# A decoder layer on eight cores: small loads and the cum store move from SP's DMA queue to ACT's

## The chip, the cores and the metric

The kernel runs on 8 cores of one Trainium2 chip, one sequence of the batch on each core, with no traffic between cores. The time is the device time in microseconds of the slowest core. TensorE is called PE in the profile, VectorE DVE, ScalarE ACT, GpSimd POOL and SyncE SP.

## What is computed

The input is x, 8 sequences of 128 rows of 512, in float32. The layer is a Mamba-2 mixer, a cross attention and a feed-forward layer with LoRA, each with a residual, of which only the mixer matters here:

```python
proj = einsum('bsd,ed->bse', layernorm(x), in_proj_w)      # gate 8192, hs 8192, B 1024, C 1024, dt 128
hs, B, C = silu(causal_conv4(hBC))                         # 4 taps per channel, with a bias
dt = clip(softplus(dt + dt_bias), 0, 100)                  # 128 heads
A_cum = cumsum(dt * -exp(A_log))                           # over the 128 rows
L = exp(A_cum[l] - A_cum[s])  for s <= l, else 0           # one 128 x 128 matrix for each head
Y = (C B^T * L) (hs * dt) + hs * D
out = rmsnorm_by_group(Y * silu(gate)) * norm_w @ out_proj_w.T
```

## The kernel before

**Weights.** They come as chunks of 1 MB (128 rows of 8 KB, or somewhat less for the attention) into a ring of RING = 6 slots. SP issues the chunks in the order of the list CHUNKS: hs 0, B 0, C 0, hs 1, gate 0, hs 2, gate 1, hs 3, out 0 and so on. Chunk n + 6 waits until chunk n has been used. The later chunks are split into a high part (ACT or DVE) and a low part (POOL and DVE) ahead of their products; the first ones are used as they are.

**The start.** SP loads x, the weights of dt (wdt), dt_bias (dtb) and A_log (al), then chunk 0, then four parameter tables: conv bias (cb), D (dsk), norm_w (nw) and the conv taps (cw), then chunks 1 to 5. x is normalized and transposed; ACT makes its high part and a plain copy (`x_ready`). PE multiplies by wdt, ACT adds dtb (z), and a chain of 17 DVE operations ends in dt, the running sum cum and the part cum_l that is left when cum_h, a rounded copy made by ACT, is taken off.

**Decay logs.** For each head PE needs the differences of cum. It gets them from a product of ten rows: seg_l holds the values of cum (high and low) of four heads beside rows of ones, and seg_r holds the pattern of -1 beside those values in another layout. To bring cum into these layouts, SP stores cum_h and cum_l to a scratch tensor in DRAM, waits for both stores (s_cum), and loads them again: four DMAs for seg_l and four for seg_r, of which two bring the first quarter (s_seg) and two the rest (s_seg2). The pattern itself is written by ACT (`quad_rows`) and must be there first (s_quad).

**Order on ACT at the start.** quad_rows(0), x_ready(0), exp of al (waits for s_par0, which dtb and al raise), z, one exp, quad_rows(1), the rows of hs 0 (a copy from PSUM), first_tap of hs 0 (waits for s_par, which cb, dsk, nw and cw raise), cum_h, the rows and the first tap of B, dtT, the rows and the first tap of C, the first exp of decay logs. An engine runs its instructions in order, so each stands behind the one ahead of it.

**Order on PE at the start.** The dt product, hs 0's product, half of B's, the transposes of hs 0's rows, the other half of B's, the transpose of dt, half of C's, the transposes of B's rows, the rest of C's, half of hs 1's, the transposes of C's rows, the rest of hs 1's, and then the first decay logs, ahead of which PE waits for s_seg (the later wait, for s_seg2 at t = 0, is L1042).

Of the kernel before, what the change touches and what calls it, by code (L numbers as in the profile page):

```python
# [10 lines left out]
F32 = mybir.dt.float32  # L11
# [27 lines left out]
QUADS = NH // 4  # L39
SLOT = KT * CH  # L40
RING, HIGHS, LOWS = 6, 5, 3
DECAYS = 5
BURST = 4
DT_OPS, LN_OPS, POOL_CONSTANTS = 17, 3, 16
# [55 lines left out]
def chunk_cols(kind):  # L100
    return {"wk": KT * XW, "wv": KT * XW, "wq": KT * XW, "wo": XT * D, "lora": KT * 128 + D}.get(kind, SLOT)
# [9 lines left out]
def decoder_layer(nc, x_d, ctx_d, w_in, w_dt, conv_w, conv_b, dt_bias, a_log, d_skip, norm_w, w_out,  # L111
                  wk_d, wv_d, wq_d, wo_d, lora_d, lora_w, w_ffn, bias_d, out_d):
    cum_d = nc.dram_tensor("cum_scratch", (NH, 2, S), F32, kind="Internal").ap()

    with ExitStack() as ctx:
        def sb(name, shape, dt=F32):
            return ctx.enter_context(nc.sbuf_tensor(name, shape, dt))
# [4 lines left out]
        def sem(name):  # L122
            return ctx.enter_context(nc.semaphore(name))
# [27 lines left out]
        cw = sb("cw", [128, CONV_TILES, TAPS])  # L151
        cb = sb("cb", [128, CONV_TILES])
        dtb = sb("dtb", [128, 1])
        al = sb("al", [128, 1])
        ea = sb("ea", [128, 1])
        dsk = sb("dsk", [128, NH])
        nw = sb("nw", [128, INTER // 128])
# [5 lines left out]
        with ExitStack() as start:  # L163
            def sb0(name, shape, dt=F32):
                return start.enter_context(nc.sbuf_tensor(name, shape, dt))
            wdt = sb0("wdt", [128, KT, NH])
# [3 lines left out]
            p = sb0("p", [128, S])  # L170
            dt = sb0("dt", [128, S])
            cum = sb0("cum", [128, S])
            cum_h = sb0("cum_h", [128, S], F32R)
            cum_l = sb0("cum_l", [128, S], F32R)
            pattern = sb0("pattern", [128, 4])

        with ExitStack() as mixer:
# [18 lines left out]
            with ExitStack() as quads:  # L196
                seg_r = quads.enter_context(nc.sbuf_tensor("seg_r", [128, QUADS // 4, 4 * S], F32R))
                seg_l = quads.enter_context(nc.sbuf_tensor("seg_l", [128, QUADS // 4, S], F32R))
# [28 lines left out]
        s_x, s_ctx, s_par0, s_par, s_par2 = (sem(n + "_loaded") for n in ("x", "context", "dt_parameters", "parameters", "late_parameters"))  # L227
        s_wdt = sem("dt_weights_loaded")
# [5 lines left out]
        s_ln, s_lnr, s_xn, s_xnT, s_xT, s_xh, s_xl = sem("norm_chain"), sem("norm_root"), sem("normed"), sem("normed_transposed"), sem("x_ready"), sem("x_high"), sem("x_low")  # L234
        s_dtp, s_z, s_ea, s_exp0 = sem("dt_projected"), sem("dt_biased"), sem("a_exp"), sem("dt_exp")
        s_quad, s_dc, s_ch, s_dtt, s_dtT = sem("quad_rows"), sem("dt_chain"), sem("cum_hi"), sem("dt_transposed"), sem("dt_ready")
        s_cum, s_seg, s_seg2 = sem("cum_stored"), sem("first_seg_loaded"), sem("seg_loaded")
        s_pj = sem("projection_read")
        s_preT, s_tap, s_conv, s_silu = sem("rows_transposed"), sem("first_tap"), sem("tap_added"), sem("conv_silu")
        s_cb, s_cbm = sem("cb_product"), sem("cb_masked")  # L240
# [17 lines left out]
        def order(kind, i):  # L258
            return PROJECT.index((kind, i))
# [9 lines left out]
        def freed(kind, i):  # L269

            if (kind, i) not in SPLITS:
                return [(s_used, done(kind, i))]
            return [(s_low[who], SPLITS.index((kind, i)) + 1) for who in s_low]
# [50 lines left out]
        DT_CUM = DT_OPS - 2  # L324


        @block.sync
        def _(sp):
            def chunk(n):
                kind, i = CHUNKS[n]  # L330
                if n >= RING:
                    for done_, value in freed(*CHUNKS[n - RING]):
                        sp.wait_ge(done_, value)
                data = w_in[first[kind] + i] if kind in first else src[kind][i] if kind in src else whole[kind]
                sp.dma_start(ring[:, n % RING, 0:chunk_cols(kind)], data).then_inc(s_w[n % RING], 16)

            first = {"gate": 0, "hs": NB, "B": 2 * NB, "C": 2 * NB + NBC}
            src = {"out": w_out, "wq": wq_d, "wo": wo_d}
            whole = {"wk": wk_d, "wv": wv_d, "lora": lora_d, "ffn": w_ffn}
            sp.dma_start(res[:, :], x_d).then_inc(s_x, 16)  # L340
            sp.dma_start(wdt[:, :, :].rearrange("p k h -> p (k h)"), w_dt).then_inc(s_wdt, 16)
            for tile, value in ((dtb, dt_bias), (al, a_log)):
                sp.dma_start(tile[:, :], value).then_inc(s_par0, 16)
            chunk(0)
            for tile, value in ((cb, conv_b), (dsk, d_skip), (nw, norm_w)):
                sp.dma_start(tile[:, :], value).then_inc(s_par, 16)
            sp.dma_start(cw[:, :, :].rearrange("p t k -> p (t k)"), conv_w).then_inc(s_par, 16)
            for n in range(1, RING):
                chunk(n)

            sp.wait_ge(s_ch, 1)
            sp.dma_start(cum_d[:, 0, :], cum_h[:, :].bitcast(F32)).then_inc(s_cum, 16)
            sp.wait_ge(s_dc, DT_OPS)
            sp.dma_start(cum_d[:, 1, :], cum_l[:, :].bitcast(F32)).then_inc(s_cum, 16)
            chunk(RING)
            sp.wait_ge(s_cum, 32)
            sp.wait_ge(s_quad, 3)
            byquad = cum_d.rearrange("(k u j) r l -> k u j r l", k=4, j=4)
            for k in range(4):
                sp.dma_start(seg_l[32 * k + 2:32 * k + 10, :, :].bitcast(F32),  # L360
                             byquad[k].rearrange("u j r l -> (j r) u l")).then_inc(s_seg, 16)
            for us, done_ in ((slice(0, 1), s_seg), (slice(1, QUADS // 4), s_seg2)):
                for r in range(2):
                    sp.dma_start(seg_r[r:128:32, us, :].bitcast(F32).rearrange("k u (j l) -> k (u j) l", j=4),
                                 byquad[:, us, :, r, :].rearrange("k u j l -> k (u j) l")).then_inc(done_, 16)
            chunk(RING + 1)
            for n in range(RING + 2, len(CHUNKS)):
                chunk(n)
                if n == RING + 4:
                    sp.dma_start(cin[:, :], ctx_d).then_inc(s_ctx, 16)  # L370
                    sp.dma_start(lw[:, :], lora_w).then_inc(s_par2, 16)
            sp.wait_ge(s_res, NG)
            sp.dma_start(bias[:, :], bias_d).then_inc(s_bias, 16)
            sp.wait_ge(s_yo, 1)
            sp.dma_start(out_d, yo[:, :]).then_inc(s_end, 16)
            sp.wait_ge(s_end, 16)
# [87 lines left out]
        def _(act):  # L464
            def copy(dst, src, done, **kw):
                nc.scalar.activation(dst, src, ACT.Copy, **kw).then_inc(done, 1)  # L466
# [10 lines left out]
            def quad_rows(part):  # L477

                n = QUADS // 8
                copy(seg_r[:, part * n:(part + 1) * n, :].rearrange("p u (j l) -> p u j l", j=4),  # L480
                     pattern[:, :].unsqueeze(1).unsqueeze(3).broadcast_to([128, n, 4, S]), s_quad)

            act.wait_ge(s_pc, 12)
            quad_rows(0)
            x_ready(0)
# [7 lines left out]
            def rows(kind, i):  # L493

                n, u = order(kind, i), unit(kind, i)
                act.wait_ge(s_used, done(kind, i))
                if u >= 2:
                    act.wait_ge(s_preT, u - 1)
                copy(pre[:, u % 2], PJ[n % 2][:, :], s_pj)
# [46 lines left out]
                copy(dst, src[0:XD, :].rearrange("p (h s) -> p h s", s=S), s_kqTe)  # L546

            quad_rows(1)
            rows("hs", 0)
            act.wait_ge(s_par, 64)  # L550
            first_tap("hs", 0)
            act.wait_ge(s_dc, DT_CUM + 1)
            copy(cum_h[:, :], cum[:, :], s_ch)
            rows("B", 0)
            first_tap("B", 0)
            act.wait_ge(s_dtt, 1)
# [329 lines left out]
        def _(pe):  # L886
# [150 lines left out]
            for t in range(NB):  # L1037
                late = burst(t)
                if t:
                    g_transposed(t - 1)  # L1040
                if t == 0:
                    pe.wait_ge(s_seg2, 16 * 2)  # L1042
                for b in late[:1]:
                    decay_logs(b)
                if t == NB - 2:
                    pe.wait_ge(s_ctx, 16)
                    pe.wait_ge(s_hsTe, t + 1)
                    transposes(T1, pieces(cin, KT, 128), s_cinT)
                if t + 2 < NB:
                    project("hs", t + 2)  # L1050
                for b in late[1:2]:
                    decay_logs(b)
                mixed(t)
                if t + 2 < NB:
                    rows_transposed("hs", t + 2)
                if t == CB_AT:
                    multiply_bc(1)
                for b in late[2:3]:
                    decay_logs(b)
                for kind, i in extra(t):  # L1060
                    project(kind, i)
                if t:
                    out_product(t - 1)
                for b in late[3:]:
                    decay_logs(b)
                if t + 1 < NB:
                    hs_transposed(t + 1)
                    project("gate", t + 1)
                for kind, i in extra(t):
                    rows_transposed(kind, i)  # L1070
# [179 lines left out]
```

## Time and profile before

| | |
|---|---|
| median of 2 runs | 379.81 us (379.27 to 380.36) |
| profiled execution, device time | 372.98 us |
| profiled execution, span of the slowest core | 371.3 us (core 3) |
| spans of the eight cores | 361.7 to 371.3 us |
| busy share on core 3 | PE 88%, DVE 72%, ACT 54%, POOL 48% |
| moved by DMA on core 3 | 66.26 MB, 178 GB/s mean |

The span runs from the first to the last instruction of a core. The profiled execution took 1.7 us more than its span, and lies 1.8% below the median of the timed runs. Times of the trace below are microseconds from the start of the span of the core that is named.

### The profile page before, as it was taken

The numbers are of one execution on the slowest core, as the hardware profiler recorded it, in microseconds if no ns is written. First come the engines' busy times: TensorE is split into PE (matmuls) and PEld (weight loads), VectorE is DVE, ScalarE is ACT, GpSimd is POOL, SyncE is SP. The second block draws the span as 40 slices with busy tenths as digits, with TensorE's granted clock in tenths as the row PEclk, the third lists the DMA queues.
The fourth block names the chain that finished last, engine by engine and source line by source line (L and its number), as shares of the span: only waits on it lengthen the run. The fifth ranks groups of instructions, "written<-read, shape, count | busy, mean of one in ns | idle before, by whom it ended". The sixth has DMA issues, their size and how long they took to land.

```text
span 371.3 us, 4429 instructions; the slowest of 8 cores (361.7 to 371.3 us)
## 1 busy us (share of the span) xinstructions
PE 326.2 (88%) x1477; PEld 232.2 (63%) x1477; DVE 267.8 (72%) x437; ACT 199.5 (54%) x315; POOL 179.0 (48%) x106
## 2 busy tenths in 40 slices
PE   6792996989993989999989889979899979799996
PEld 5350554766662766657666555847677658688774
DVE  2573098899498979595999987599988643746841
ACT  4350597585656464868556364845452644434301
POOL 5000066755394764554694572549445646422241
PEclk9897698989997999999999969998999998989999
DMA  6994866071549156617277460844644355700000
GB/s 163 313 342 136 312 230 249 0 290 50 223 151 373 47 184 270 265 75 290 84 307 262 157 260 2 339 160 182 260 148 177 119 219 200 260 6 2 0 2 29
DMA packets 11814, 66.26 MB, mean 178 GB/s; under 512 B 1936, under 2 KB 2960, under 8 KB 5008
## 3 DMA queue, kind: packets, MB, share of 16 engines
q1 hardware_dynamic: 11792, 65.98, 48.2%
q8 instruction: 12, 0.20, 0.2%
q14 instruction: 10, 0.08, 0.1%
HBM read 65.58 MB, written 0.39 MB: 178 GB/s over the span
## 4 chain that ended last, share of the span: by engine, by line
PE 49%; DVE 15%; issue 14%; POOL 7%; ACT 7%; DMA 6%; SPq 1%; DVEq 0%; ACTq 0%; POOLq 0%
PE project L920 15%; PE out_sum L920 8%; PE transposed L892 5%; PE project L926 5%; POOL low L302 4%; PE decay_logs L983 4%; PE mixed L992 4%; DVE low L302 3%; PE decay_logs L982 3%; DVE conv L742 3%; DMA ring<-w_in_dram 2%; DMA cum_scratch<-cum_l 2%; DVE decay L755 2%; PE project L1131 1%; PE decay_logs L1106 1%
## 5 line engine op out<-in xcount | busy, mean ns | idle before, releaser
L302 POOL TENSOR_TENSOR low<-ring,high 128x1228 fp32r<-128x1228 f32 (+1 forms) x41 | 128.6, 3150 | 44.6 <-DVE high L694 24.1
L302 DVE TENSOR_TENSOR low<-ring,high 128x820 fp32r<-128x820 f32 (+1 forms) x41 | 76.1, 1882 | 8.5 <-PE project L926 6.4
L420 POOL TENSOR_TENSOR xch<-hsT,dtT 128x512 f32<-128x512 f32 x16 | 16.7, 1044 | 125.7 <-ACT hsT L466 96.2
L920 PE MATMUL project<-high,xh 128*128 128x512 f32 (+1 forms) x148 | 65.8, 445 | 0.7 <-ACT xh L466 0.7
L466 ACT ACTIVATE high<-ring 128x2048 fp32r<-128x2048 f32 (+1 forms) x36 | 65.8, 1833 | 1.1 <-DMA ring<-wq_dram 0.7
L920 PE MATMUL project<-low,xh 128*128 128x512 f32 (+1 forms) x148 | 62.3, 421 | 0.0
L920 PE MATMUL out_sum<-ring,gm 128*128 128x512 f32 x128 | 58.0, 596 | 0.0
L742 DVE SCALAR_TENSOR_TENSOR conv<-transposed,cw,conv 128x127 f32<-128x127 f32 (+2 forms) x192 | 50.5, 339 | 1.2 <-ACT conv L509 1.1
L926 PE MATMUL project<-high,xl 128*128 128x512 f32 (+1 forms) x148 | 40.6, 397 | 0.0
L920 PEld LDWEIGHTS out_sum<-ring,gm 128*128 128x128 f32 x128 | 23.2, 190 | 23.9 <-issue 23.7
L920 PEld LDWEIGHTS project<-high,xh 128*128 128x128 f32 x148 | 31.4, 212 | 7.2 <-ACT xh L466 1.2
L539 ACT ACTIVATE ysum<-g 128x512 f32<-128x512 f32 x16 | 10.1, 632 | 47.6 <-DVE g L808 47.6
L920 PEld LDWEIGHTS project<-low,xh 128*128 128x128 f32 x148 | 31.3, 212 | 5.0
L509 ACT ACTIVATE conv<-transposed,cb,cw 128x128 f32<-128x128 f32 x64 | 24.2, 461 | 16.6 <-PE transposed L892 16.6
L926 PEld LDWEIGHTS project<-high,xl 128*128 128x128 f32 x148 | 29.2, 199 | 6.1
L992 PEld LDWEIGHTS mixed<-xch,decay 128*128 128x128 f32 x256 | 30.6, 191 | 2.2 <-issue 1.0
L992 PE MATMUL mixed<-xch,decay 128*128 128x64 f32 x256 | 30.8, 273 | 0.1
L755 DVE TENSOR_TENSOR decay<-decay,cbm 128x1024 f32<-128x1024 f32 x16 | 30.4, 1900 | 0.2
L535 ACT ACTIVATE decay<-decay_logs 128x1024 f32<-128x1024 f32 x16 | 16.4, 1027 | 22.4 <-PE decay_logs L983 22.4
L762 DVE TENSOR_TENSOR gm<-transposed,nw 128x512 f32<-128x512 f32 x16 | 11.0, 690 | 23.5 <-PE transposed L892 23.5
L920 PE MATMUL project<-ring,xT 128*128 128x512 f32 x48 | 25.9, 684 | 2.2 <-DMA ring<-w_in_dram 2.2
L982 PE MATMUL decay_logs<-future,ident_r 128*128 128x512 f32 x32 | 18.0, 562 | 7.2 <-DMA seg_r<-cum_scratch 7.0
(147 smaller groups left out, 449.7 us busy)
## 6 DMA issues: line engine op xcount, KB each, us to landing
ring<-w_in_dram SPq DMA_DIRECT2D x36, 1024.0 KB, 9.0
ring<-w_out_dram SPq DMA_DIRECT2D x16, 1024.0 KB, 6.3
ring<-wq_dram SPq DMA_DIRECT2D x4, 768.0 KB, 5.6
ring<-wo_dram SPq DMA_DIRECT2D x4, 768.0 KB, 6.6
ring<-w_ffn_dram SPq DMA_DIRECT2D x1, 1024.0 KB, 7.6
ring<-wk_dram SPq DMA_DIRECT2D x1, 768.0 KB, 4.8
ring<-wv_dram SPq DMA_DIRECT2D x1, 768.0 KB, 4.2
ring<-lora_dram SPq DMA_DIRECT2D x1, 512.0 KB, 4.9
```

The costliest lines, as they stand in the source:

```text
L302: subtract(lo[:, cols], raw[:, cols], hi[:, cols].bitcast(F32), ALU.subtract).then_inc(s_low[who], 1)
L420: pool.tensor_tensor(xch[:, t % 2].rearrange("p (h c) -> p h c", h=HB), rows, dtT[:, heads].unsqueeze(2).broadcast_to([128, HB, HP]), ALU. ...
L466: nc.scalar.activation(dst, src, ACT.Copy, **kw).then_inc(done, 1)
L509: nc.scalar.activation(unit_out(kind, i)[:, c, :], unit_bank(kind, i)[:, c * S:(c + 1) * S], ACT.Identity, scale=cw[:, tile + c, TAPS - 1: ...
L535: nc.scalar.activation(decay[:, b % DECAYS].rearrange("p h l -> p (h l)"), DF[:, :], ACT.Exp).then_inc(s_exp, 1)
L742: stt(dst[:, c, back:S], src[:, c * S:(c + 1) * S - back], cw[:, tile + c, tap:tap + 1], dst[:, c, back:S], ALU.mult, ALU.add).then_inc(s_ ...
L755: tt(m, m, cbm[:, b // BPG:b // BPG + 1, :].broadcast_to([128, HB, S]), ALU.mult).then_inc(s_m, 1)
L892: ins = nc.tensor.transpose(dst[0:src.shape[1], c * S:(c + 1) * S], src, ident[:, :])
L920: ins = mm(dst, x, w, start=start and k == 0, stop=stop and not lows and k == len(terms) - 1)
L926: ins = mm(dst, x, w, start=False, stop=stop and k == len(lows) - 1)
L982: mm(dst.rearrange("p (j l) -> p j l", j=4), ident_r[:, :], future[:, :].unsqueeze(1).broadcast_to([128, 4, S]), start=True, stop=False)
L992: ins = mm(Y[:, h * HP:(h + 1) * HP], decay[:, t % DECAYS, h, :], xch[:, t % 2, h * HP:(h + 1) * HP], start=True, stop=True)
```

## The change

The seven small loads (wdt, dtb, al, cb, dsk, nw, cw) are issued by ACT ahead of all its work, and go through ACT's DMA queue. SP issues x and then chunks 0 to 5 without anything between them. ACT makes cum_h as soon as the running sum is there, ahead of the rows of hs 0, and issues both stores of cum itself. It waits for them behind the first tap of hs 0, and issues the reload there: the same four DMAs for seg_l and, in place of four, two for seg_r, which bring it whole. The semaphore s_seg2 and PE's wait for it are gone; PE waits for all six DMAs ahead of the first decay logs. SP's later chunks no longer stand behind the stores and the reload.

```diff
@@ SP @@
             sp.dma_start(res[:, :], x_d).then_inc(s_x, 16)
-            sp.dma_start(wdt[:, :, :].rearrange("p k h -> p (k h)"), w_dt).then_inc(s_wdt, 16)
-            for tile, value in ((dtb, dt_bias), (al, a_log)):
-                sp.dma_start(tile[:, :], value).then_inc(s_par0, 16)
-            chunk(0)
-            for tile, value in ((cb, conv_b), (dsk, d_skip), (nw, norm_w)):
-                sp.dma_start(tile[:, :], value).then_inc(s_par, 16)
-            sp.dma_start(cw[:, :, :].rearrange("p t k -> p (t k)"), conv_w).then_inc(s_par, 16)
-            for n in range(1, RING):
+            for n in range(RING):
                 chunk(n)
 
-            sp.wait_ge(s_ch, 1)
-            sp.dma_start(cum_d[:, 0, :], cum_h[:, :].bitcast(F32)).then_inc(s_cum, 16)
-            sp.wait_ge(s_dc, DT_OPS)
-            sp.dma_start(cum_d[:, 1, :], cum_l[:, :].bitcast(F32)).then_inc(s_cum, 16)
             chunk(RING)
-            sp.wait_ge(s_cum, 32)
-            sp.wait_ge(s_quad, 3)
...
-            for us, done_ in ((slice(0, 1), s_seg), (slice(1, QUADS // 4), s_seg2)):
...
             chunk(RING + 1)
@@ ACT, ahead of its first wait @@
+            act.dma_start(wdt[:, :, :].rearrange("p k h -> p (k h)"), w_dt).then_inc(s_wdt, 16)
+            for tile, value in ((dtb, dt_bias), (al, a_log)):
+                act.dma_start(tile[:, :], value).then_inc(s_par0, 16)
+            for tile, value in ((cb, conv_b), (dsk, d_skip), (nw, norm_w)):
+                act.dma_start(tile[:, :], value).then_inc(s_par, 16)
+            act.dma_start(cw[:, :, :].rearrange("p t k -> p (t k)"), conv_w).then_inc(s_par, 16)
             act.wait_ge(s_pc, 12)
             quad_rows(0)
@@ ACT @@
             quad_rows(1)
+            act.wait_ge(s_dc, DT_CUM + 1)
+            copy(cum_h[:, :], cum[:, :], s_ch)
+            act.wait_ge(s_ch, 1)
+            act.dma_start(cum_d[:, 0, :], cum_h[:, :].bitcast(F32)).then_inc(s_cum, 16)
+            act.wait_ge(s_dc, DT_OPS)
+            act.dma_start(cum_d[:, 1, :], cum_l[:, :].bitcast(F32)).then_inc(s_cum, 16)
             rows("hs", 0)
             act.wait_ge(s_par, 64)
             first_tap("hs", 0)
-            act.wait_ge(s_dc, DT_CUM + 1)
-            copy(cum_h[:, :], cum[:, :], s_ch)
+            act.wait_ge(s_cum, 32)
+            act.wait_ge(s_quad, 3)
+            byquad = cum_d.rearrange("(k u j) r l -> k u j r l", k=4, j=4)
+            for k in range(4):
+                act.dma_start(seg_l[32 * k + 2:32 * k + 10, :, :].bitcast(F32),
+                              byquad[k].rearrange("u j r l -> (j r) u l")).then_inc(s_seg, 16)
+            for r in range(2):
+                act.dma_start(seg_r[r:128:32, :, :].bitcast(F32).rearrange("k u (j l) -> k (u j) l", j=4),
+                              byquad[:, :, :, r, :].rearrange("k u j l -> k (u j) l")).then_inc(s_seg, 16)
             rows("B", 0)
@@ PE, at t == 0 @@
-                if t == 0:
-                    pe.wait_ge(s_seg2, 16 * 2)
```

## Rows read from the trace of the kernel before

**Rows 1.** The list of cores: span and mean granted clock.

```profile
core 0: 361.7 us, clock 0.948
...
core 3: 371.3 us, clock 0.940
...
core 6: 367.5 us, clock 0.949
```

**Rows 2.** The chain that ended last, core 3: start, duration, what.

```profile
21.34 8.23 DMA cum_scratch<-cum_l
...
32.00 3.67 DMA seg_r<-cum_scratch
```

**Rows 3.** Timeline of core 3: start, duration, engine, line, operation, idle time before.

```profile
0.78 1.28 ACT L466 ACT_TABLE_LOAD   x1 [0.78 <-PEq L1243]
...
3.88 1.91 ACT L466 ACTIVATE seg_r<-pattern 128x2048 fp32r<-128x2048 f32 x1 [1.82 <-POOL pattern L401]
...
7.13 0.60 ACT L466 ACTIVATE xh<-transposed 128x512 fp32r<-128x512 f32 x1 [1.33 <-PE transposed L892]
...
9.46 0.37 ACT L489 ACTIVATE z<-mixed,dtb 128x128 f32<-128x128 f32 x1 [1.16 <-PE mixed L1022]
...
11.58 7.08 PE L920 MATMUL project<-ring,xT 128*128 128x512 f32 x12 [2.15 <-DMA ring<-w_in_dram]
...
15.64 0.42 DVE L729 TENSOR_TENSOR_SCAN cum<-ones,p 128x128 f32<-128x128 f32 x1
...
16.98 0.60 ACT L466 ACTIVATE pre<-project 128x512 f32<-128x512 f32 x1 [4.68 <-PE project L920]
...
19.20 1.51 ACT L509 ACTIVATE conv<-transposed,cb,cw 128x128 f32<-128x128 f32 x4 [1.62 <-PE transposed L892]
...
35.72 0.80 PE L982 MATMUL decay_logs<-future,ident_r 128*128 128x512 f32 x1 [7.04 <-DMA seg_r<-cum_scratch]
```

**Rows 4.** Windows of core 3: length, busy per engine, PEclk, DMA share, GB/s.

```profile
35.70:46.00 10.30, 10.28 (x25) 5.21 (x26) 0.00 (x0) 4.78 (x7) 0.00 (x0) 0.62 0.90 315
```

**Rows 5.** Two chunk issues of core 3 (chunks 1 and 5), each with its landing.

```profile
L335 SPq DMA_DIRECT2D ring<-w_in_dram x1: 674/674/674, 6.8 to 6.8; - x1
...
DMA to landing us min/median/max: 9.2/9.2/9.2
...
L335 SPq DMA_DIRECT2D ring<-w_in_dram x1: 640/640/640, 9.0 to 9.0; - x1
...
DMA to landing us min/median/max: 20.1/20.1/20.1
```

**Rows 6.** Timelines of core 0 (first) and core 6: the first decay_logs.

```profile
31.85 0.80 PE L982 MATMUL decay_logs<-future,ident_r 128*128 128x512 f32 x1 [4.12 <-DMA seg_r<-cum_scratch]
...
36.75 0.79 PE L982 MATMUL decay_logs<-future,ident_r 128*128 128x512 f32 x1 [6.60 <-DMA seg_r<-cum_scratch]
```

**Rows 7.** The page's groups: the high parts, with their idle time.

```profile
L466 ACT ACTIVATE high<-ring 128x2048 fp32r<-128x2048 f32 (+1 forms) x36 | 65.8, 1833 | 1.1 <-DMA ring<-wq_dram 0.7
```

**Rows 8.** Timeline of core 3, what SP issues (start, duration of the issue).

```profile
4.58 2.20 SPq L347 DMA_DIRECT2D cw<-conv_w_dram  x1
...
21.98 0.78 SPq L335 DMA_DIRECT2D ring<-w_in_dram  x1
...
29.59 1.70 SPq L360 DMA_DIRECT2D seg_l<-cum_scratch  x4
31.33 2.28 SPq L364 DMA_DIRECT2D seg_r<-cum_scratch  x4
```

**Rows 9.** DMA issues of core 3 up to 60 us: KB, us to landing.

```profile
cw<-conv_w_dram SPq DMA_DIRECT2D x1, 160.0 KB, 7.8
...
dtb<-dt_bias_dram SPq DMA_DIRECT2D x1, 0.5 KB, 3.0
al<-a_log_dram SPq DMA_DIRECT2D x1, 0.5 KB, 3.6
```

**Rows 10.** Timeline of core 1: the exp of al and its wait.

```profile
10.08 0.20 ACT L487 ACTIVATE ea<-al 128x1 f32<-128x1 f32 x1 [1.93 <-DMA al<-a_log_dram]
```

More of the change, by code:

```diff
@@ L236, in decoder_layer @@
         s_quad, s_dc, s_ch, s_dtt, s_dtT = sem("quad_rows"), sem("dt_chain"), sem("cum_hi"), sem("dt_transposed"), sem("dt_ready")
-        s_cum, s_seg, s_seg2 = sem("cum_stored"), sem("first_seg_loaded"), sem("seg_loaded")
+        s_cum, s_seg = sem("cum_stored"), sem("seg_loaded")
         s_pj = sem("projection_read")
@@ L340, in _ @@
             sp.dma_start(res[:, :], x_d).then_inc(s_x, 16)
-            sp.dma_start(wdt[:, :, :].rearrange("p k h -> p (k h)"), w_dt).then_inc(s_wdt, 16)
-            for tile, value in ((dtb, dt_bias), (al, a_log)):
-                sp.dma_start(tile[:, :], value).then_inc(s_par0, 16)
-            chunk(0)
-            for tile, value in ((cb, conv_b), (dsk, d_skip), (nw, norm_w)):
-                sp.dma_start(tile[:, :], value).then_inc(s_par, 16)
-            sp.dma_start(cw[:, :, :].rearrange("p t k -> p (t k)"), conv_w).then_inc(s_par, 16)
-            for n in range(1, RING):
+            for n in range(RING):
                 chunk(n)
-            sp.wait_ge(s_ch, 1)
-            sp.dma_start(cum_d[:, 0, :], cum_h[:, :].bitcast(F32)).then_inc(s_cum, 16)
-            sp.wait_ge(s_dc, DT_OPS)
-            sp.dma_start(cum_d[:, 1, :], cum_l[:, :].bitcast(F32)).then_inc(s_cum, 16)
             chunk(RING)
-            sp.wait_ge(s_cum, 32)
-            sp.wait_ge(s_quad, 3)
[L358 to L361, printed above, removed]
-            for us, done_ in ((slice(0, 1), s_seg), (slice(1, QUADS // 4), s_seg2)):
-                for r in range(2):
-                    sp.dma_start(seg_r[r:128:32, us, :].bitcast(F32).rearrange("k u (j l) -> k (u j) l", j=4),
-                                 byquad[:, us, :, r, :].rearrange("k u j l -> k (u j) l")).then_inc(done_, 16)
             chunk(RING + 1)
```

## The prediction, written before the change was run

> **What bounds the kernel now.** I read four views, in this order. The list of cores first: the span is the slowest core's, and the eight differ, 361.7 us on core 0 against 371.3 on core 3 [rows 1]. Then the chain that ended last, for core 3: TensorE carries most of it, but near 21 us it leaves TensorE, and this is the stretch that the change touches. It runs from the store of cum's low part, 8.23 us from issue to landing, to the reload, whose last needed transfer takes 3.67 us [rows 2]. Third, the timeline: TensorE has no work for 7.04 us before the first decay_logs at 35.72, and in the stretch behind it its granted clock is 0.62, so part of that stretch ran at 1.2 instead of 2.4 GHz [rows 3, 4]. Fourth, the DMA side. The store is late because it stands in SP's queue behind chunks 1 to 5, issued from 6.83 us on. Chunk 1 lands at 6.8 + 9.2 = 16.0 us and chunk 5 at 9.0 + 20.1 = 29.1; the store lands at 21.34 + 8.23 = 29.57, half a microsecond later [rows 2, 5]. So this queue passes one 1 MB chunk in (29.1 - 16.0)/4 = 3.3 us, and what stands in it waits its turn.
>
> Does a microsecond here reach the end? The cores answer. The first decay_logs starts at 31.85 us on core 0, 35.72 on core 3, 36.75 on core 6 [rows 3, 6]; their spans are 361.7, 371.3 and 367.5 [rows 1]. A core that is 3.9 or 4.9 us later here ends 9.6 or 5.8 us later. I carry differences one to one, and keep in mind that it may be more. Later stages don't hang on loads: the high parts, which read the ring first, waited 1.1 us in all for anything [rows 7], so that chunk 7 leaves earlier than now buys nothing.
>
> **The change, part by part (core 3).** I follow one number, the start of decay_logs, 35.72 now.
>
> 1. SP loses seven small loads ahead of chunks 0 and 1. They cost some 0.45 us of issue each (four of seg_l take 1.70), and the one of cw 2.20 us [rows 8]. Chunk 0 is issued near 1.2 instead of 2.6 us. Now the first product waits for it until 11.58 [rows 3]; it could start near 9.5, when the low part of x is there. Worth up to 2 us, if nothing else is late.
>
> 2. ACT gains those seven issues ahead of everything: 7 x 0.45 = 3.2 us, up to 5 with one stall as cw's [rows 8], and the table load of 1.28 us stands beside them [rows 3]. Now its first copy of 1.91 us runs from 3.88, and x's high part starts at 7.13 [rows 3]; afterwards 0.8 + 3.2 + 1.3 + 1.9 = 7.2 us, just in time without a stall. So this costs between 0 and 1.5 us on the chain to z; I take 0.5.
>
> 3. When do the small loads land? Now dtb and al land about 3 to 3.6 us after issue, ahead of all weights; cw, behind chunk 0 alone, takes 7.8 [rows 9]. Afterwards both queues feed the same 16 engines, and SP's holds six, soon seven, chunks. No row shows two filled queues. The bounds are: each small load lands 3.6 us after its issue, as al does now; or the lot drains only with the chunks, the last at 20 to 29 us, as chunk 5 does [rows 5]. Which end is nearer? Core 1 shows that small loads don't get by: there al, issued at 2.17 us with only wdt and dtb ahead of it, kept ACT until 10.08 [rows 10], twice its time on core 3. I take alternate service: a small load (128 rows over 16 engines, so 8 packets on each) goes out packet against packet with one chunk (128 rows too). One pair then takes 3.3 us for the chunk and 0.8 for the small packets (al trails dtb by 1 us now [rows 9]), 4.1 us. From 4.7 us on, with x and wdt in: dtb with chunk 0 at 8.8, al with chunk 1 at 12.9, then cb, dsk, nw, and cw with chunk 5 at 4.7 + 6 x 4.1 = 29.3.
>
> The Trainium skill (DMA: Bandwidth & Descriptors, Queues, rings and completion order) says that each engine goes round between its queues and changes only after a whole packet; its Rules for kernel authors add that spreading DMAs over SP and ACT saves issue time and no more. By that rule a small load has to let the same count of chunk packets pass; by al's own row it would be in after 3.6 us, and the step would cost nothing.
>
> 4. The dt chain. ea waits for al, and z stands behind ea on ACT: z moves from 9.46 to 13.4 us, and cum, 6.6 us behind z now (15.64 + 0.42), to 20.0 [rows 3].
>
> 5. cum's high copy moves up on ACT, from behind first_tap to right after the scan. If z stayed, the low store would leave near 17 instead of 21.34 us [rows 2]. With z late it is 20.4 and 21.1. The copy of hs 0's rows, now at 16.98 [rows 3], goes behind these issues and one wait for VectorE: 21.2.
>
> 6. first_tap of hs 0 waits for all four parameter loads, so for cw: 29.4 to 30.9 us, against 19.2 to 20.7 now [rows 3].
>
> 7. The two stores are behind cw in ACT's queue, beside chunks 6 and 7 (chunk 6 can leave near 13 us, when hs 0 is used, instead of 21.98 [rows 8]). ACT waits for them before it issues the reload. Bounds: they are in when first_tap is done, 30.9, as if nothing stood beside them; or each takes a turn with a chunk, 29.3 + 2 x 3.7 = 36.7. I take the middle, 34.
>
> 8. The reload: four loads of seg_l took 1.70 us of issue, four of seg_r 2.28 [rows 8]; two remain of the latter, so some 2.9 us on ACT, until 36.9. Behind them on ACT stand rows and first tap of B, dtT, rows of C; TensorE waits for each, since the transposes of B stand in the middle of C's product. That path, by the present durations: rows 0.6, transposes 0.6, four taps 1.5, dtT 0.3, rows 0.6, transposes 0.45, half a product 1.9 6.0 us (the rows and the taps are those of [rows 3], the rest are estimates from the same kinds of instruction beside them). decay_logs: 36.9 + 6.0 = 42.9, by which time the reload, some 3.7 us after its last issue [rows 2], is in.
>
> 9. One fewer wait on TensorE and two fewer DMAs: nothing; at t = 0 all had landed long before.
>
> Sum: 42.9 - 35.72 = +7.2 us. TensorE comes to decay_logs with the slow clock again, as now, so nothing of the 0.62 is given back. Profiled execution: 372.98 + 7.2 = 380.2. The median of the runs shown is 379.81, 1.8% above the profiled one; the same difference on it gives 387.0. Bounds within this case: step 7 at its ends gives +4.1 and +9.9, and if cores carry it more than one to one, up to +12: 384 to 392.
>
> **Rivals.**
>
> A, the other side: the small loads get by the chunks (each in within some 4 us, al by 6 to 9). Its place is step 3, and it decides as soon as al is in by about 9.5 us, when z is due anyway, and cw by 18. Then ACT: cum_h at 16.6, issues until 17.8, rows 18.4, first tap 20.2, stores in by then or a little later, reload issued until 23.1, and 6.0 us of path: decay_logs at 29.2, -6.5 us. TensorE idles in shorter pieces, and may keep its full clock through the stretch that shows 0.62 now, at most 3 us more: -6 to -9, 371 to 374; I put it at 372. For it: only bytes would matter, and the small loads have few. Against it: core 1's al.
>
> B, a wait in the place of a wait: the small loads are late by less (al near 11, cw near 22), z and the store win and lose about the same, and the ACT-side serialization of step 8 (reload issues ahead of B) takes back what the early store brings. decay_logs between 33 and 38: -3 to +3, time 377 to 383. For it: core 0 is 4.9 us ahead of core 6 with the same program [rows 6], so something beside the order of issue paces the loads, and a small load might find gaps.
>
> C, the change doesn't do what it says: ACT's queue is not a second one in effect, and all lands in order of issue. Then the parameters come before chunk 1 as now, the store behind chunk 6, and the result is B's upper end or somewhat more, 383 to 386.
>
> **How the numbers follow.** My forecast has 0.45, A 0.28, B 0.20, C 0.07. The forecast is +7.2, 387.0 us. A difference under 2% (7.6 us) is about what a measurement of this kernel can't tell from none. Slower by more than that needs over 387.4: half of my case and a little of C, 0.26. Faster needs under 372.2: somewhat under half of A, and a bit for carrying more than one to one, 0.16. The rest, 0.58, is within 2%. The range reaches from A's middle, 371, to the far part of my case, 391; it leaves out about 0.1 below and 0.08 above.
>
> **What the changed kernel's profile would show.** Right: ACT's ea waits for a DMA of al until about 13 us; hs 0's first tap waits for a parameter load until about 29; the reload's issues are on ACT's queue near 34 to 37 us, and B's rows stand behind them; the first decay_logs is near 43 and waits for TensorE's own products, not for seg_r. Wrong: al lands by 8 us and first_tap waits for no DMA; then step 3 fails, and rival A's 29 is to be looked for. If al is late and cw is not, the order of service is another than turn by turn. One thing could hide all of it: cores differ by 6 to 10 us with the same program [rows 1].

## The result, and the profile after

The changed kernel takes 385.36 us (median of 11 runs, 383.44 to 400.0) against 377.98 for the one before (10 runs, 369.25 to 382.96): 7.4 us more by the medians. The ratio is 1.0414 (95% interval 1.0305 to 1.0524), slower, and more than twice the 1.9% that was forecast; it goes by the runs counted as fast, but each of the five such runs of the changed kernel holds two or more cores whose mean clock is below 0.89, so it carries clock as well as kernel. Run again on another chip, the same two kernels gave 387.20 (6 runs) against 379.38 (17 runs), ratio 1.0202 (1.0098 to 1.0306), which doesn't settle whether the loss is above 2%. The profiled execution took 382.38 us with a span of 380.6, against 372.98 and 371.3.

The spans first. The columns are those of [rows 1].

```profile
core 0: 376.7 us, clock 0.946
...
core 3: 374.6 us, clock 0.945
...
core 6: 380.6 us, clock 0.875
```

Core 6 is the longest here, and its mean clock is 0.875, not 0.95. So the slowest core alone misleads: core 3 went from 371.3 to 374.6, core 0 from 361.7 to 376.7. Over all eight, the mean span went from 365.3 to 375.8 us, +10.5; on cores 0 to 5 alone, whose clock is 0.93 or more in both executions, it rose by 8.7.

The page of the changed kernel shows a queue that was not there before, with many packets and few bytes.

```profile
q1 hardware_dynamic: 9936, 65.02, 52.1%
q10 hardware_dynamic: 1848, 0.96, 1.0%
```

Next, the DMA issues of core 3 up to 60 us (KB, us from issue to landing), which answer to [rows 9].

```profile
res<-x_dram SPq DMA_DIRECT2D x1, 256.0 KB, 5.3
wdt<-w_dt_dram ACTq DMA_DIRECT2D x1, 256.0 KB, 5.5
...
cw<-conv_w_dram ACTq DMA_DIRECT2D x1, 160.0 KB, 23.4
...
dsk<-d_skip_dram ACTq DMA_DIRECT2D x1, 64.0 KB, 17.7
cum_scratch<-cum_h ACTq DMA_DIRECT2D x1, 64.0 KB, 8.5
cum_scratch<-cum_l ACTq DMA_DIRECT2D x1, 64.0 KB, 9.4
cb<-conv_b_dram ACTq DMA_DIRECT2D x1, 40.0 KB, 16.0
nw<-norm_w_dram ACTq DMA_DIRECT2D x1, 32.0 KB, 20.7
dtb<-dt_bias_dram ACTq DMA_DIRECT2D x1, 0.5 KB, 8.9
al<-a_log_dram ACTq DMA_DIRECT2D x1, 0.5 KB, 12.7
```

Add the times of issue (1.25 for dtb, 1.72 for al, 2.20 for cb, 3.36, 3.90, 4.97 for the rest) and the small loads land at 10.2, 14.4, 18.2, 21.1, 24.6 and 28.4 us: one every 3 to 4 us, whether it holds 0.5 KB or 160. SP's chunks 0 to 6 land on the same core at 9.8, 14.2, 18.0, 20.9, 24.0, 28.2 and 30.9 (each issue with its own landing). One small load lands with one chunk, in pairs.

What this does to the engines is in the timeline of core 3, which answers to [rows 3, 8].

```profile
5.63 1.28 ACT L445 ACT_TABLE_LOAD   x1 [5.63 <-issue]
...
6.13 0.69 DVE L683 BATCH_NORM_STATS2 bn<-res 128x6 f32<-128x512 f32 x1 [5.08 <-DMA res<-x_dram]
...
9.27 0.60 ACT L445 ACTIVATE xh<-transposed 128x512 fp32r<-128x512 f32 x1 [0.43 <-PE transposed L890]
...
12.27 7.27 PE L918 MATMUL project<-ring,xT 128*128 128x512 f32 x12
...
14.39 0.20 ACT L472 ACTIVATE ea<-al 128x1 f32<-128x1 f32 x1 [4.04 <-DMA al<-a_log_dram]
14.50 0.35 ACT L474 ACTIVATE z<-mixed,dtb 128x128 f32<-128x128 f32 x1
...
21.11 0.31 ACT L445 ACTIVATE cum_h<-cum 128x128 fp32r<-128x128 f32 x1 [3.79 <-DVE cum L727]
...
22.57 0.60 ACT L445 ACTIVATE pre<-project 128x512 f32<-128x512 f32 x1 [1.15 <-DVE cum_l L729]
...
28.39 1.51 ACT L494 ACTIVATE conv<-transposed,cb,cw 128x128 f32<-128x128 f32 x4 [5.21 <-DMA cw<-conv_w_dram]
...
31.23 2.67 ACTq L547 DMA_DIRECT2D seg_l<-cum_scratch  x4
...
33.94 1.18 ACTq L550 DMA_DIRECT2D seg_r<-cum_scratch  x2
...
35.17 0.60 ACT L445 ACTIVATE pre<-project 128x512 f32<-128x512 f32 x1 [5.27 <-issue]
...
35.82 1.12 PE L890 MATMUL mixed<-ident,pre 128*128 128x128 f32 x4 [6.83 <-ACT pre L445]
...
36.73 5.27 PE L918 MATMUL project<-ring,xT 128*128 128x512 f32 x8
...
43.59 0.79 PE L980 MATMUL decay_logs<-future,ident_r 128*128 128x512 f32 x1
```

Read down the brackets: x itself is late (6.1 us, with wdt now beside it in the other queue; 3.7 in e1 below, where wdt stands behind it), ea waits 4.04 us for al, the first tap waits 5.21 us for cw, and B's rows stand behind the reload. TensorE waits 6.83 us for those rows. At 43.59 decay_logs waits for no DMA any more: the wait of 7.04 us before [rows 3] is gone, and the work ahead of it takes longer instead. The windows of core 3 (columns as in [rows 4]) show that TensorE does this work at a mean granted clock of 0.70, a part of it at 1.2 GHz:

```profile
35.00:43.60 8.60, 7.78 (x21) 4.02 (x21) 3.16 (x12) 4.00 (x11) 0.00 (x0) 0.70 0.36 87
35.70:46.00 10.30, 10.18 (x25) 5.02 (x26) 5.14 (x20) 4.17 (x12) 0.00 (x0) 0.79 0.47 130
```

Cores 0 (first) and 6, which answer to [rows 6]:

```profile
47.05 0.79 PE L980 MATMUL decay_logs<-future,ident_r 128*128 128x512 f32 x1
...
43.44 0.79 PE L980 MATMUL decay_logs<-future,ident_r 128*128 128x512 f32 x1
```

The start of the first decay_logs, mean of the eight cores, went from 33.81 to 44.21 us, +10.4. Set beside the +10.5 of the mean span this looks like one to one, and it isn't. Behind decay_logs the changed kernel runs at full clock, where the kernel before had 0.62 (columns as in [rows 4]):

```profile
43.60:53.90 10.30, 10.22 (x37) 5.22 (x36) 5.45 (x14) 8.54 (x15) 2.04 (x2) 1.00 0.72 242
```

On core 3 the granted clock is 0.50 from 35 to 40 us in both kernels. Before, these are the decay logs and what follows; now they are the products of B and C ahead of them. So part of the loss comes back. The first copy of transposed hs (hsT), before and after on core 3:

```profile
45.69 0.60 ACT L466 ACTIVATE hsT<-transposed 128x512 f32<-128x512 f32 x1 [2.47 <-PE transposed L892]
...
50.20 0.60 ACT L445 ACTIVATE hsT<-transposed 128x512 f32<-128x512 f32 x1
```

Its mean over the eight cores went from 43.41 to 50.82 us, +7.4, which is 3.0 less than at decay_logs. On cores 0 to 5 the three figures are +10.8 at decay_logs, +7.8 at hsT and +8.7 at the end. Cores 6 and 7, whose mean clock was 0.949 and 0.958 before and 0.875 and 0.879 now, ended 13.1 and 18.7 us later and lift the mean to +10.5. The stage is where the loss arises; what reaches the end is some 8 to 9 us.

### The profile page after: what moved, and what is told of

It reads as the page before. It is cut to its first block, busy times and chain, and to the rows that moved or that the text cites. A ratio compares the mean times of both kernels' runs of the same rounds, so it can differ in the third digit from the quotient of the medians.

```text
span 380.6 us, 4426 instructions; the slowest of 8 cores (371.3 to 380.6 us)
## 1 busy us (share of the span) xinstructions
PE 342.7 (90%) x1477; PEld 244.5 (64%) x1477; DVE 267.6 (70%) x437; ACT 199.9 (53%) x315; POOL 176.3 (46%) x106
## 4 chain that ended last, share of the span: by engine, by line
PE 59%; issue 12%; DVE 11%; POOL 7%; DMA 6%; ACT 4%; ACTq 1%; DVEq 0%; POOLq 0%
PE project L918 17%; PE out_sum L918 12%; PE project L924 7%; PE transposed L890 6%; PE mixed L990 5%; POOL low L302 4%; DMA al<-a_log_dram 4%; PE decay_logs L981 4%; PE decay_logs L980 3%; DVE low L302 2%; DMA cum_scratch<-cum_l 2%; DVE conv L740 2%; PE project L1127 1%; PE decay_logs L1102 1%; POOL dhs L403 1%
## 5 line engine op out<-in xcount | busy, mean ns | idle before, releaser
L302 POOL TENSOR_TENSOR low<-ring,high 128x1228 fp32r<-128x1228 f32 (+1 forms) x41 | 127.0, 3109 | 47.6 <-DVE high L692 22.9
L918 PE MATMUL out_sum<-ring,gm 128*128 128x512 f32 x128 | 65.0, 656 | 0.0
L918 PEld LDWEIGHTS out_sum<-ring,gm 128*128 128x128 f32 x128 | 25.4, 208 | 27.3 <-issue 27.2
L924 PE MATMUL project<-high,xl 128*128 128x512 f32 (+1 forms) x148 | 42.8, 416 | 0.0
L990 PEld LDWEIGHTS mixed<-xch,decay 128*128 128x128 f32 x256 | 33.8, 209 | 2.3 <-issue 1.0
L753 DVE TENSOR_TENSOR decay<-decay,cbm 128x1024 f32<-128x1024 f32 x16 | 35.0, 2185 | 0.2
L924 PEld LDWEIGHTS project<-high,xl 128*128 128x128 f32 x148 | 31.1, 213 | 5.8
L990 PE MATMUL mixed<-xch,decay 128*128 128x64 f32 x256 | 34.0, 291 | 0.1
L918 PE MATMUL project<-ring,xT 128*128 128x512 f32 x48 | 28.6, 742 | 0.0
L445 ACT ACTIVATE pre<-project 128x512 f32<-128x512 f32 x20 | 11.8, 592 | 17.8 <-PE project L924 11.4
```

Source lines behind the costliest of these rows:

```text
L302: subtract(lo[:, cols], raw[:, cols], hi[:, cols].bitcast(F32), ALU.subtract).then_inc(s_low[who], 1)
L753: tt(m, m, cbm[:, b // BPG:b // BPG + 1, :].broadcast_to([128, HB, S]), ALU.mult).then_inc(s_m, 1)
L918: ins = mm(dst, x, w, start=start and k == 0, stop=stop and not lows and k == len(terms) - 1)
L924: ins = mm(dst, x, w, start=False, stop=stop and k == len(lows) - 1)
L990: ins = mm(Y[:, h * HP:(h + 1) * HP], decay[:, t % DECAYS, h, :], xch[:, t % 2, h * HP:(h + 1) * HP], start=True, stop=True)
```

## Experiments

For each kernel I read three things: the median beside that of the kernel before on the same chip; the start of decay_logs, mean of the eight cores; and the mean span of those cores whose mean clock was at least 0.92, over all runs, because how many cores of a run fall to 0.85 to 0.90 differs from run to run.

| kernel | median, before beside it | decay_logs | span at clock 0.92 or more (before beside it) |
|---|---|---|---|
| before | | 33.8 | 366.2 (210 cores) |
| after | 385.36, 377.98 | 44.2 | 374.5 |
| after_again | 387.20, 379.38 | 45.1 | 376.5 (367.1) |
| e1_cum_act | 386.60, 377.47 | 40.4 | 371.6 (365.7) |
| e2_par_act | 383.86, 377.47 | 40.3 | 372.0 (365.7) |
| e3_packed | 381.81, 377.47 | 43.1 | 374.2 (365.7) |
| e4_held | 387.51, 377.47 | 42.7 | 374.3 (365.7) |
| e6_early_h | 378.37, 379.38 | 34.2 | 366.3 (367.1) |
| e7_reload_late | 390.17, 379.38 | 45.2 | 377.0 (367.1) |
| e5_hold | 374.58, 379.38 | 28.6 | 359.9 (367.1) |
| e8_hold_packed | 367.48, 378.75 | 28.4 | 359.4 (365.8) |
| e9_act_held | 369.52, 378.75 | 33.5 | 364.1 (365.8) |

### The change cut in two: e1 and e2

e1 puts the small loads back on SP, e2 moves the small loads alone.

```diff
 # e1: the changed kernel, SP as in the kernel before down to chunk 5
-            act.dma_start(wdt[:, :, :] ...   (and the six after it)
+            sp.dma_start(wdt[:, :, :] ...    (in its old place, as the six)
 # e2: the kernel before
+            for n in range(RING): chunk(n)   (right behind x, on SP)
+            act.dma_start(wdt[:, :, :] ...   (and the six after it, on ACT)
```

> The changed kernel with the seven small loads back on SP in the places of before; only cum's high part, the stores and the reload are ACT's. Theory (turn-by-turn service of the two queues, mostly the parameter loads' fault): al is in by 6 us, z at 9.5, no wait of first_tap for cw, stores leave at 17 and take one chunk's turn each, landing near 24 to 26; the reload is issued by 28, and the first decay_logs is at 33 to 38 because the reload itself shares turns with chunks 4 to 7. Time 0 to 2% above before. Rival (the order on ACT costs the most, the parameter loads little): the time stays near the changed kernel's, 3% or more above before, decay_logs at 42 or later.

> The kernel before with only the seven small loads issued by ACT ahead of its work; cum_h, stores and reload are as before. Theory: al in at 14.5, cw at 29, first tap of hs 0 at 29.3, cum_h behind it at 31, the stores through SP's queue, by then empty, in at 33.5, reload issued until 38, first decay_logs at 39 to 41; 1.5 to 2.5% above before, so more than half of the change's loss. Rival (the parameter loads cost little): decay_logs within 2 us of before, 32 to 37, time within 1%.

e1: 1.0116 (0.9998 to 1.0234), unclear, decay_logs at 40.4 us, later than the 33 to 38 of the theory. The issues of stores and reload, and their landings, on core 3:

```profile
16.09 0.35 ACTq L538 DMA_DIRECT2D cum_scratch<-cum_h  x1
...
28.61 2.21 ACTq L548 DMA_DIRECT2D seg_l<-cum_scratch  x4
...
32.13 0.60 ACT L452 ACTIVATE pre<-project 128x512 f32<-128x512 f32 x1 [11.16 <-issue]
...
40.06 0.79 PE L981 MATMUL decay_logs<-future,ident_r 128*128 128x512 f32 x1
...
cum_scratch<-cum_h ACTq DMA_DIRECT2D x1, 64.0 KB, 9.3
cum_scratch<-cum_l ACTq DMA_DIRECT2D x1, 64.0 KB, 12.1
```

The store of cum_l leaves at 16.49 instead of 21.34 and lands at 28.6 instead of 29.57: five microseconds of earlier issue bought one. I had expected 24 to 26, one turn for each store; the first store in an idle queue beside a full one took 8 to 9 us, the second 3 more. Meanwhile ACT stands for 11.16 us at its wait and its issues, and B's rows with it. The reload is issued from 28.6 us on, mean of the cores, against 28.8 before, so the 6.6 us that e1 loses by decay_logs come from what stands behind ACT's wait, not from a later reload.

e2: decay_logs at 40.3 us, 4 of 4 runs at 383.4 or above, without an interval. al and cw came at 15 and 28 us as in the changed kernel, and the stores, then in an empty queue, took 1.8 us.

```profile
15.31 0.20 ACT L486 ACTIVATE ea<-al 128x1 f32<-128x1 f32 x1 [5.07 <-DMA al<-a_log_dram]
...
27.97 1.51 ACT L508 ACTIVATE conv<-transposed,cb,cw 128x128 f32<-128x128 f32 x4 [9.26 <-DMA cw<-conv_w_dram]
...
cum_scratch<-cum_l SPq DMA_DIRECT2D x1, 64.0 KB, 1.8
```

So each half costs about 6.5 us in this stage, both together 10.4. They overlap: neither is "most" of the loss, and my expectation that the parameter loads were is not borne out.

### Taking the late parameters away: e3 and e4

```diff
 # e3: one table par = [cw | cb | dtb | al | dsk | nw], 128 x 594, in place of six DMAs
+            act.dma_start(par[:, :], params).then_inc(s_par, 16)
 # e4: the changed kernel, SP
             chunk(0)
+            sp.wait_ge(s_par, 64)
             for n in range(1, RING):
```

> The changed kernel with the six parameter tables beside wdt packed into one table of 2.4 KB a row, one DMA of 128 rows on ACT's queue in place of six, the same bytes. Theory (packets take turns, bytes don't matter): everything is in with the second small load, al and cw both near 9 to 10 us in place of 14.5 and 29; z near 10.5, stores in at 24 to 27, first decay_logs at 34 to 37; time within 1% of before. Rival (bytes count, or ACT's queue is slow by itself): the table lands at 20 us or later and decay_logs stays above 42.

> The changed kernel in which SP issues chunk 1 and later ones only when the parameters (cb, dsk, nw, cw) have landed. Theory: with only chunk 0 beside them the six small loads are in by 10 to 11 us; z near 10.5; chunk 1 lands at 16 to 17 as before, rows of hs 0 near 18; stores then share turns with chunks 1 to 6 and land near 26; decay_logs near 36; time within 1% of before. Rival (ACT's queue is slow by itself): cw lands after 20 us although SP's queue is empty.

The packing did its part. On core 3 of e3 the table of 297 KB lands 10.9 us after issue, where cw's 160 KB in the last of six took 23.4:

```profile
par<-params_dram ACTq DMA_DIRECT2D x1, 297.0 KB, 10.9
...
cum_scratch<-cum_l ACTq DMA_DIRECT2D x1, 64.0 KB, 12.1
```

Bytes count for little beside the number of DMAs (or of their packets; the runs don't separate these): dtb's 0.5 KB, first behind wdt in the changed kernel, landed at 10.2 us, the 297 KB in the same place at 12.1. In e4, with chunk 0 alone beside them, ea ran at 10.0 us and the first tap at 20.8 (means of the cores). But decay_logs moved only from 44.2 to 43.1 and 42.7, where I had forecast 34 to 37 for e3 and 36 for e4. z came at 11.8 and 11.3 us, against 9.5 in e1, so that the stores left 2 us later than there; and they landed near 31 on the mean, 12 us after issue beside the chunks (the row of cum_l above). The medians were 1.1% and 2.7% above before (e4's ratio 1.0123, 0.998 to 1.0265, unclear; none for e3). My theory named the wrong one of two late arrivals: with the parameters early, the stores and ACT's wait for them set the stage.

### Time of issue or place in the queue: e6, and the block on ACT: e7

```diff
 # e6: the kernel before, ACT
             quad_rows(1)
+            act.wait_ge(s_dc, DT_CUM + 1)
+            copy(cum_h[:, :], cum[:, :], s_ch)
             rows("hs", 0)
 # e7: e1, with ACT's wait for s_cum and the six reload issues moved
 #     from behind first_tap("hs", 0) to behind first_tap("C", 0)
```

> The kernel before, with cum's high part made by ACT ahead of the rows of hs 0 and nothing else; the stores leave SP 4 us earlier but still behind chunk 5. Theory (queue position, not time of issue): the stores land when chunk 5 does, near 28 to 29.5 as before, and decay_logs is where it was, 31.5 to 37; time within 1%. Rival (time of issue counts): decay_logs 3 to 4 us earlier, 1% faster.

> As e1_cum_act, with ACT's wait for the stores and the reload issues placed behind the first tap of C, so that nothing that TensorE waits for stands behind them. Theory (the 12 us between the stage's first tap and B's rows are ACT standing at its wait): B's and C's products run through until 29 as before, the stores land at 28.6 as in e1, the reload is issued until 32 and in by 34 to 35; decay_logs at 34 to 36 against 40.4 in e1; time about that of before, 0 to 1.5% above. Rival (the path behind the reload's issue is bound elsewhere): decay_logs stays at 39 or later.

e6 is as forecast: issued 4 to 5 us earlier, the stores still land with chunk 5 (13.2 us on core 3 in place of 8.2), decay_logs 34.2 against 33.8, span 366.3 against 367.1. Time of issue buys nothing while the same chunks stand ahead.

e7 went the other way. B's and C's products ran through until 28, and then:

```profile
31.84 1.46 ACTq L557 DMA_DIRECT2D seg_r<-cum_scratch  x2
...
45.21 0.80 PE L981 MATMUL decay_logs<-future,ident_r 128*128 128x512 f32 x1 [16.32 <-DMA seg_r<-cum_scratch]
```

With TensorE running, B 0 and C 0 were used early, so SP sent chunks 7, 8 and 9 at 21, 25 and 29 us, and the reload went out beside three chunks, which landed at 35.2, 39.6 and 42.7: it took 12 us from its last issue. In e1 ACT's block had held TensorE, and TensorE had held SP's chunks: two chunks landed by 36.8, the next was only issued then, and the reload was in before TensorE asked for it at 40.06. In the changed kernel nothing stood beside it from 34.2 to 40.3. The block (11.16 us in e1) kept two of the three chunks away, beside which the reload took 12.

### Shortening what stands beside or ahead: e5, e8, e9

```diff
 # e5: e6, and on SP only chunks 1 to 3 ahead of the stores
-            for n in range(1, RING):
+            for n in range(1, 4):
                 chunk(n)
...
             sp.dma_start(cum_d[:, 1, :], cum_l[:, :].bitcast(F32)).then_inc(s_cum, 16)
-            chunk(RING)
+            chunk(4)
             sp.wait_ge(s_cum, 32)
...             (the reload)
+            chunk(5)
+            chunk(6)
             chunk(RING + 1)
 # e8: e5 with e3's one table, on SP between wdt and chunk 0
 # e9: e1, and on SP:
-            for n in range(1, RING):
+            for n in range(1, 4):
                 chunk(n)
+            sp.wait_ge(s_cum, 32)
+            chunk(4)
+            sp.wait_ge(s_seg, 96)
+            chunk(5)
```

> The kernel before with two edits: ACT makes cum's high part ahead of the rows of hs 0, and SP issues only chunks 1 to 3 ahead of the stores, chunk 4 behind them and chunk 5 behind the reload; everything on SP's queue. Theory (what counts is how many chunk packets stand ahead, on either queue): the stores leave at 17 and land at 23 to 24, behind chunk 3 and not behind chunk 5; the reload is in near 29; first decay_logs at 28.5 to 31 on every core in place of 31.7 to 36.8; 1 to 2.5% faster than before. Rival (later stages take it back, as gate 0 and hs 2 come late): decay_logs early, but spans within 2 us of before.

> e5_hold with the six parameter tables packed into one DMA of 2.4 KB rows between wdt and chunk 0. Theory (small loads cost by packets, not by bytes): chunk 0 lands near 9 to 10 us in place of 11.4, al is there by 8, all that follows moves up by 1 to 2 us; first decay_logs at 26.5 to 28.5; 0.3 to 0.6% faster than e5_hold, 1.5 to 3% faster than before. Rival (the 300 KB ahead of chunk 0 cost what the packets did): decay_logs as in e5_hold, 28.6 on the mean of the cores, or ea later than 9 us.

> e1_cum_act (stores and reload on ACT's queue, small loads on SP's), with SP issuing only chunks 1 to 3 at first, chunk 4 when the stores have landed and chunk 5 when the reload has. Theory (the second queue is as fast as SP's once the stream beside it is short): stores in at 23 to 25 in place of 28.6, reload issued by 28.5 and in by 31; B's rows then stand behind the issues as in e1, decay_logs at 34 to 37 in place of 40.4; time within 1% of before. Rival (a store through ACT's queue takes 9 to 12 us whatever stands beside it): reload issued from 28 on, decay_logs at 39 to 41.

e5, core 3: the reload is issued from 22.50 in place of 29.59 and decay_logs starts at 26.93 in place of 35.72.

```profile
22.50 1.70 SPq L360 DMA_DIRECT2D seg_l<-cum_scratch  x4
...
26.93 0.50 PE L984 MATMUL decay_logs<-future,ident_r 128*128 128x512 f32 x1
...
26.90:37.20 10.30, 10.22 (x36) 5.36 (x36) 5.71 (x15) 8.47 (x15) 2.04 (x2) 1.00 0.90 309
```

TensorE comes to it at 2.4 GHz: the clock of the 10.3 us behind it (last row) is 1.00, not 0.62. decay_logs starts 5.2 us earlier on the mean of the cores and hsT 8.4 us earlier, since the slow stretch is gone too; the span at full clock is 7.2 us shorter than before's on the same chip, so later stages took back about 1. The median is 374.58 against 379.38 (1.3% less, without an interval). e8 is the fastest kernel of this study, 367.48 against 378.75, 3.0% by the medians; its ratio is 0.9806 with a wide interval (0.9492 to 1.0121), so a gain is likely rather than shown. Its decay_logs, 28.4, is at the end of what I forecast and no better than e5's 28.6, as its rival said. The packing did move the reload: it is issued from 20.8 us on, mean of the cores, against 23.5 in e5. But on five of the eight cores of e8, and on six of e5, decay_logs no longer waits for any DMA; what TensorE has to do ahead of it is the limit there. Core 3 of e8:

```profile
27.98 0.80 PE L980 MATMUL decay_logs<-future,ident_r 128*128 128x512 f32 x1
```

e9 shows that ACT's queue is not slow by itself. With only chunks 2 and 3 still to land beside it (chunk 1 was in at 15.6) the low store takes 5.5 us on core 3, in place of 12.1 in e1. Through SP's own queue, behind the same chunks, it took 6.1 (e5), so the second queue is hardly faster either. The ratio is 0.9924 (0.9875 to 0.9973), the same within 2%, with decay_logs at 33.5 and B's rows still behind ACT's issues.

```profile
cum_scratch<-cum_h ACTq DMA_DIRECT2D x1, 64.0 KB, 4.5
cum_scratch<-cum_l ACTq DMA_DIRECT2D x1, 64.0 KB, 5.5
```

### The size of the loss: after_again

> The changed kernel once more, for its per-core spans and clocks beside those of before on the same chip. Theory (the first stage alone): at the same granted clock a core of it takes 7 to 10 us more than one of before, and the share of cores with a mean clock near 0.87 is about the same in both. Rival (the change also makes more cores lose clock): that share is larger by a factor of 1.5 or more, and the slowest core is nearly always such a core in the changed kernel and only at times in the one before.

At a clock of 0.92 or more a core of the changed kernel took 376.5 us against 367.1, at 0.85 to 0.90 it took 383.4 against 374.6: 9.4 and 8.8 us. The share of cores in the lower group was 26 of 48 against 54 of 136 on the same chip, a factor of 1.36, short of the 1.5 that the rival wanted; e6, whose stage is that of before, had 56 of 96 there. In the first measurement it was 58 of 96 for the changed kernel; of the runs of before beside it only the profiled one has its clocks on record. So nothing shows that the change makes cores lose clock. It is not excluded either: e9 had 6 of 80 where before had 46 of 136 beside it, and why is open.

## Why the prediction was right or wrong

- **What bounds the stage**: right as to the place, the chain through the store and the reload. The rule of one to one was not: +10.8 at decay_logs became +8.7 at the end on cores 0 to 5, and in e5 -5.2 became -7.2. Both later kernels come to decay_logs at full clock, and that is worth 3 us.
- **Step 1** (first product earlier): wrong on core 3. Chunk 0 landed at 9.8, but x and its parts were late, and the product began at 12.27, not before 11.58. On the mean of the cores it began at 11.0 against 11.3.
- **Step 2** (0.5 us taken): too small. The table load came behind the issues, at 5.63, and x landed at 6.1 in place of 4.0; x's high part moved from 7.13 to 9.27, 2.1 us. al hid it.
- **Step 3** (turn by turn): borne out, one small load with each chunk. al was forecast for 12.9 us and came at 14.4, cw for 29.3 and came at 28.4; rivals A and C fall with these landings. The rule of the Trainium skill (DMA: Bandwidth & Descriptors, Queues, rings and completion order), that an engine changes queues only after a packet, fits the pairs in the landings above.
- **Steps 4 to 6**: z at 14.5 (forecast 13.4), first tap at 28.39 (29.4).
- **Step 7**: the stores were in at 31.2 us on core 3, at the lower bound and not at the 34 that I took.
- **Step 8**: the reload's issues were forecast at 2.9 us and took 3.9 (31.23 to 35.12). The path from B's rows to decay_logs was forecast at 6.0 us and took 8.4 (35.17 to 43.59). Present durations were those at full clock; after a wait, eight matmuls took 5.27 us that take 3.60 when TensorE has been busy.
- **The sum, the step that failed**: steps 7 and 8 cancel, and decay_logs came at 43.59 on core 3 against 42.9. The miss is in "35.72 now". I took the loss from a late core and called it the kernel's. Four cores stood near 31.8 before, and they lost 11.5 to 15.2 us, core 3 only 7.9. Afterwards seven of the eight stand at 43.4 to 44.4 us and core 0 at 47.05, however early their chunks came before. The term +7.2 measured +10.4 on the mean.
- **"Nothing of the 0.62 is given back"**: failed too, the other way. The slow clock moved ahead of decay_logs, into step 8's path (the eight matmuls took 1.7 us more), and the stretch behind ran at 1.00. Of the +10.4, 3.0 came back by hsT, which leaves +7.4 there. So that the medians differ by 7.4 us where the sum said 7.2 is luck: two errors of about 3 us cancel. Core 3 itself, on which the sum was made, ended only 3.3 us later.
- **The rest of the ratio**: cores at a clock of 0.92 or more took 374.5 us against 366.2 and 376.5 against 367.1, 2.3% and 2.6% more. The forecast gave both kernels the same clock. The runs behind 1.0414 hold cores below 0.89, and such a core took 383.4 us where one at full clock took 376.5 (after_again). Applied to 379.81 us, 1.0414 is 395.5, past the 391 of the range, whose upper end was built on core 3's bounds and had no term for the clock. Whether the change or chance gave these runs their cores of lower clock stays open.
- **The rest of the list**: the marks set for "right" all came, ea's wait for al, the first tap's for cw, the reload's issues on ACT at 31 to 35. What I also got wrong is the weight inside the case: I put the loss on the parameter loads, and e1 to e4 show two late arrivals side by side.

## What to carry to other kernels

A second DMA queue beside a stream of large loads is no fast lane: a small transfer in it waits about one large one for each small DMA ahead of it, and for itself one (the parameters) to nearly three (the first store). Shorten the stream ahead of the urgent transfer (hold the chunks that nobody needs yet), and pack small tables into one DMA. Before a DMA wait goes onto a computing engine, list what stands behind it; and before such a block is taken away, ask what it was holding back, as in e7. Cost a change on the mean of the cores as well as on the slowest, for the early cores may have more to lose. And follow the loss past the stage: where TensorE's slow stretch falls can give back 3 of 10 us.

## What the runs showed of the hardware

- Six DMAs of 0.5 to 160 KB on one queue, beside 1 MB chunks on the other, landed 2.9 to 4.2 us apart whatever their size. One table of 297 KB took 10.9 us, the last of the six, of 160 KB, 23.4.
- The first store into an idle second queue beside a full one took 8.7 to 9.3 us on core 3 in e1, e3, e4 and e7, two to three times a turn of 3.3 to 4.1; I had counted one, and why it is more stays open. Into an idle pair of queues it took 1.7 us (e2).
- The reload, whose loads of seg_r each go to rows of four partitions only, took 12 us from its last issue beside three chunks (e7) and 2 to 4 us without them. Whether the few partitions are to blame was not tried.
- On core 3 TensorE idled 7.04 us before the change and 6.83 after it, up to 35.72 and 35.82 us, and in both its granted clock was 0.50 (1.2 GHz) from 35 to 40 us. Before, it stood at 0.64 from 40 to 45 us, after at 0.99.
